# Group norm, dynamic 3x3 weights and a binary 3x3 convolution: three instructions moved in the order of ScalarE and VectorE

### What does this kernel compute?

```python
# _gn: group norm over 32 groups of 8 channels
# layer 0: weights that depend on the pixel
xn = _gn(x)
t = einsum('bchw,oc->bohw', xn, w1)                 # 256 -> 64 channels
t = relu(t * scale + (bn_beta - bn_mean * scale))   # scale = bn_gamma / sqrt(bn_var + 1e-5)
weight = einsum('bchw,oc->bohw', t, w2) + b2        # 9 taps x 16 groups of 16 channels
x = x + sum over the 9 taps k of weight[:, :, k] * patch_k(xn)   # patches of the padded xn
# layer 1: convolution with binary weights, 256 -> 256 channels, 3x3, padding 1
bin_w = mean(|w|) per output channel * sign(w)
x = x + conv3x3(_gn(x), bin_w)
```

### Which lines change?

Two places. On ScalarE, in block j = 1 the copy of the next block's second weight tile (`high(g, 1, ...)`) comes ahead of the block's `x1_piece` instead of after the pieces; and in all blocks of images after the second, piece 3 of the next image's x is summed in block 0 instead of block 1. On VectorE, from image 2 on, scale and bias of the x1 statistics are computed at the start of block 1, ahead of its first product, instead of behind it.

```diff
@@ ScalarE, step @@
                     if im.before and j == 1:
                         split(im.n - 1, 1 - im.parity, 0, 1)
                         split(im.n - 1, 1 - im.parity, 1, 0)
+                    if j == 1 and nxt:
+                        high(g, 1, (buf + 1) % 2)
                     if j >= 1 and im.here:
                         x1_piece(im.n, im.parity, j - 1)
                     if j < 5 and im.after and not second:
-                        for piece in ((0,1,2),(3,),(4,5),(6,7),())[j]:
+                        for piece in ((0, 1, 2, 3), (), (4, 5), (6, 7), ())[j]:
                             x_piece(im.n + 1, 1 - im.parity, piece)
                     if im.before and j > 1:
                         split(im.n - 1, 1 - im.parity, j, 1)
                     if j == 4 and im.after:
                         root(0, im.n + 1)
-                    if nxt:
+                    if j != 1 and nxt:
                         high(g, 1, (buf + 1) % 2)
@@ VectorE, step @@
                     g, buf_here = n * NB + j, (parity + j) % 2
+                    second = isinstance(n, int) and n == 1
+                    if j == 1 and im.before and not second:
+                        scale_and_bias(1, n - 1, 1 - parity)
                     if im.here:
                         dve.wait_ge(xn_ready, n * NB + min(j + 1, NB - 1) + 1)
                         products(g, parity, j, 0)
@@
-                    if j == 1 and im.before:
+                    if j == 1 and second:
                         scale_and_bias(1, n - 1, 1 - parity)
@@
-                    second = isinstance(n, int) and n == 1
```

### What did one profiled run look like?

The page is one execution under the profiler, slowest core; times in us unless marked ns, Lnnn a source line. Parts: engine busy times, 40 slices in busy tenths (PEclk is TensorE's granted clock), DMA queues, the critical chain, the costliest instruction groups (busy, mean ns, idle before and its releaser), DMA issues.

```text
span 2023.4 us, 32560 instructions
## 1 busy us (share of the span) xinstructions
PE 1970.7 (97%) x10820; PEld 959.8 (47%) x10820; DVE 1814.1 (90%) x2101; ACT 1241.6 (61%) x2120; POOL 1670.2 (83%) x792
## 2 busy tenths in 40 slices
PE   7969999999999999999999999999999999999999
PEld 3434444444444444444444444444444444444455
DVE  7998999998999989899998999989899998999866
ACT  6776575665757566575765757666575755745431
POOL 3799888888888888888888888888888888888861
PEclk9979999999999999999999999999999999999999
DMA  4100202011020200202011020200202021000001
GB/s 183 64 1 19 92 28 92 28 49 72 29 92 19 92 30 28 92 28 92 29 65 56 28 93 28 83 28 28 93 29 92 28 77 43 28 28 29 28 37 55
DMA packets 36149, 107.88 MB, mean 53 GB/s; under 512 B 2960, under 2 KB 30704, under 8 KB 31984
## 3 DMA queue, kind: packets, MB, share of 16 engines
q1 hardware_dynamic: 35952, 105.55, 13.6%
HBM read 54.16 MB, written 51.38 MB: 52 GB/s over the span
## 4 chain that ended last, share of the span: by engine, by line
PE 77%; DVE 11%; issue 6%; ACT 4%; POOL 1%; DMA 0%; DVEq 0%; SPq 0%; ACTq 0%; POOLq 0%
PE PS L1024 59%; PE PS L990 5%; PE PS L1005 4%; PE PS L979 3%; PE PS L1173 3%; DVE PROD L743 3%; ACT JUNK_X L464 2%; DVE WZ L778 2%; PE PS L1053 2%; DVE PROD L745 1%; DVE HL L786 1%; POOL X L435 1%; DVE T L771 1%; DVE PROD L747 1%; ACT PS L533 1%
## 5 line engine op out<-in xcount | busy, mean ns | idle before, releaser
L1024 PE MATMUL PS<-HL,CW 128*128 128x456 f16 (+1 forms) x7560 | 1547.0, 354 | 1.0
L435 POOL TENSOR_TENSOR X<-X,PROD 128x912 f32<-128x912 f32 x630 | 1337.9, 2124 | 89.2 <-POOL X L435 46.4
L1024 PEld LDWEIGHTS PS<-HL,CW 128*128 128x128 f16 x7560 | 708.9, 97 | 721.2 <-issue 75.1
L522 ACT ACTIVATE WH<-PS,B,MASK 96x456 f16<-96x456 f32 x336 | 243.7, 725 | 310.7 <-PE PS L990 308.3
L464 ACT ACTIVATE JUNK_X<-X 128x784 f16<-128x784 f32 (+1 forms) x464 | 410.9, 888 | 11.0 <-POOL X L435 10.6
L743 DVE TENSOR_TENSOR PROD<-PS,XN 128x2736 f32<-128x2736 f32 x112 | 336.6, 3005 | 56.5 <-PE PS L1005 38.0
L435 POOL TENSOR_TENSOR X<-PROD 128x912 f32<-128x912 f32 x105 | 223.5, 2129 | 156.6 <-DVE PROD L743 156.5
L750 DVE TENSOR_TENSOR PROD<-PS,XN 128x1824 f32<-128x1824 f32 x112 | 230.1, 2055 | 59.1 <-PE PS L1005 44.7
L511 ACT ACTIVATE T<-PS,BNF 64x228 f16<-64x228 f32 x224 | 120.3, 537 | 251.8 <-PE PS L979 248.7
L778 DVE SCALAR_TENSOR_TENSOR WZ<-PS,B,WH 96x456 f16<-96x456 f32 x336 | 228.4, 680 | 19.7 <-ACT WH L522 19.4
L745 DVE TENSOR_TENSOR PROD<-PS,XN 128x1824 f32<-128x1824 f32 x112 | 229.5, 2049 | 1.9 <-POOL X L435 1.9
(11 more groups left out here) (81 smaller groups left out, 986.9 us busy)
## 6 DMA issues: line engine op xcount, KB each, us to landing
out_dram<-X SPq DMA_DIRECT2D x111, 448.0 KB, 2.9
X<-x_dram SPq DMA_DIRECT2D x30, 1568.0 KB, 9.8
X<-x_dram SPq DMA_DIRECT2D x4, 784.0 KB, 6.5
X<-conv_w_dram SPq DMA_DIRECT2D x1, 2304.0 KB, 11.7
out_dram<-X SPq DMA_DIRECT2D x2, 224.0 KB, 1.9
X<-w2t_dram SPq DMA_DIRECT2D x1, 144.0 KB, 7.2
SEL<-sel_dram SPq DMA_DIRECT2D x1, 72.0 KB, 6.6
GAVG<-group_avg_dram SPq DMA_DIRECT2D x1, 64.0 KB, 8.0
```

What stands on the lines that cost most here:

```text
L435: pool.tensor_tensor(acc, PROD[:, 0, :, :] if i == 1 else acc, PROD[:, k, :, :], ALU.add).then_inc(added, 2 if i == 1 else 1)
L522: act.activation(WH[:, buf, :], PS[0:TPT * WROWS, WTILE, 0:WIDE], ACT.Identity, bias=B2[:, 2, i:i + 1], scale=MASK[:, :]).then_inc(high_re ...
L1024: ins = pe.matmul(PS[:, CONV + o, rows], CW[:, t, k, P * o:P * (o + 1)], HL[:, h, t, tap_of(b, k)][:, rows], start=first, stop=last)
```

### How long did it take before?

| | |
|---|---|
| time, median of 3 | 2026.3 us (2025.89 to 2028.23) |
| profiled execution | 2025.35 us, span 2023.4 us, mean granted clock 0.991 |
| TensorE matmuls (PE) | busy 1970.7 us, 97% |
| VectorE (DVE) | busy 1814.1 us, 90% |
| GpSimd (POOL) | busy 1670.2 us, 83% |
| ScalarE (ACT) | busy 1241.6 us, 61% |
| chain that ended last | PE 77%, DVE 11%, issue 6%, ACT 4%, POOL 1% |
| L464 on ACT | 464 instructions, 888 ns mean of one |

### What was predicted before the run?

TensorE was taken to bound the kernel; 14 images x 0.80 us = 11.2 us off 2026.3 gave 2015.1, and a little allowed for new waits made it 2016.0 us, range 2011.5 to 2023.5.

### Did it help?

The edit saved 0.86% of the run time.

| | before | after |
|---|---|---|
| time, median | 2027.13 us (2025.89 to 2028.23) | 2009.59 us (2009.08 to 2010.29) |
| ratio | | 0.9914, 95% interval 0.9897 to 0.9931 |
| span of the profiled execution | 2023.4 us | 2007.1 us |

The account below looks back on a forecast made before the run.

Parts of the forecast that it names:

- this wait: End of block 1: VectorE's 1.17 us wait for the copied weight tile should go, and with it TensorE's 0.80 us idle.
- the cap: Whole image: TensorE busy 119.70 of 120.70 us, so a new order can give back at most 1.0 us an image.
- Scale and bias: Block 1, VectorE: placed ahead, they make the product 0.9 to 1.1 us later, still before the broadcast at 984.82.
- The lead behind it: Block 1, behind the first product: VectorE is some 0.3 us earlier.
- The piece in block 0: Block 0, where ScalarE has slack: its later copy of the tile shifts VectorE by about 0.1 us.
- The number of images: 14 images have the new order: 14 x 0.80 = 11.2 us.
- new waits: Waits that take the freed place: a little allowed for them, from 2015.1 to 2016.0 us.
- The way to be slower: Block 1: late square root, product misses broadcast, TensorE stalls about 0.5 us in 14 images, giving 2033 us; slower chance 0.08.

### Why was the prediction right in its mechanism and wrong in its size?

**The main cause.** At the end of block 1, in images 2 to 14, ScalarE copied the weight tile behind two pieces of sums (3.6 us); VectorE waited 1.17 us for it, fell behind, and TensorE stood in block 2, which cost 1.22 us an image. Moving the copy ahead of the pieces, and nothing else, took the image from 121.11 to 119.88 us and the kernel from 2026.16 to 2012.08 us. The forecast named this wait, and it was right. It gave the gain to the two ScalarE moves together, and either is enough: with the copy put back behind the pieces the kernel took 2009.45 us, with the piece put back in block 1 it took 2008.51 us (the kernel before took 2026.68 us beside them), and the image stayed at 119.7 us in both. Each of the two removes the wait in the other's absence, beside the move on VectorE; the piece's move with neither of the others was not tried.

**The step that failed: the cap.** The prediction read TensorE as busy for 119.70 of 120.70 us and said that a new order can give back at most the 1.0 us in which it idles, of which it counted 0.80 us; the image became 1.39 us shorter. The stretch itself was 0.4 us short of a whole image, which is 121.11 us, but the gap between busy and elapsed is 1.0 us in the whole image too. What was wrong is that busy time was taken for work. A matmul's record is 354 ns long, yet eighteen of them in a fed stream take 3.64 us together, 193 ns from start to start, so 0.16 us of each record lies over the next one. Where TensorE waits, that overlap is lost, and the busy sum grows by it. The ends of these records are modelled by the profile and their starts are not, so the loss is read from the starts. The places, from TensorE's starts before and after:

| place | from start to start, before | after | lost | gap in the records before it |
|---|---|---|---|---|
| block 1, weight tile behind eight matmuls | 1.74 | 1.57 | 0.17 | 0.02 |
| block 2, its third weight tile to the second broadcast | 3.00 | 2.75 | 0.25 | 0.15 |
| block 2, that broadcast to the convolution's next matmul | 0.45 | 0.30 | 0.15 | 0.08 |
| block 2, from there to the weight tile | 2.23 | 1.41 | 0.82 | 0.65 |
| sum | | | 1.39 | 0.90 |

The first and the last place wait for a WZ of VectorE, the second for its first product, the third for the low half of x1 that it writes behind that product (L786, until 1002.46; the convolution goes on at 1002.52). At each of the four places the gap is 0.07 to 0.17 us smaller than the loss, and the two small gaps carry no idle time in brackets, so that only 0.80 us was there to be read. Over a whole image the sum of busy time fell from 120.10 to 119.61 us with the same matmuls: those 0.49 us are the rest. The experiments bear it out at both ends. With scale and bias put back the image was 0.16 us longer with a gap of 0.01 us in the records. With one more piece summed ahead of the copy, so that it came 1.68 us later, the image was 1.68 us longer, while the idle time rose by only 1.51 us. The right price stood in the trace of the kernel before: its last image has no such wait, and its block 2 took 16.62 us (first broadcasts at 1844.37 and 1860.99) against 17.85 us in the others, 1.23 us less. The Trainium skill, page "TensorE: Matmul & The Clock Gate", section "Part 2: What happens when you issue a matmul", says that a matmul's drain overlaps the fill of the next and that an isolated one cannot hide it; this trace agrees as far as modelled ends can, with 354 ns for one and 193 ns from start to start. The Trainium skill, page "Perfetto Trace Analysis", section "Identifying the Most-Contended Engine", warns that matmul busy share is a bad measure of how near TensorE is to its limit. The warning fits: here the busy time was 0.5 us an image too high before the change, and that is where the cap came from. The reason that the page gives, that pipelined instructions look smaller in the trace, does not: here a record is longer than the step from one start to the next.

**Scale and bias.** The forecast said the first product would come 0.9 to 1.1 us later and still end before the broadcast that needs it. It started 1.62 us after the block's broadcast instead of 0.66 us, that is 0.96 us later, and ended 0.42 us before the broadcast (978.26, 978.68). The lead behind it was put at 0.3 us and was 0.17 to 0.18 us. The forecast gave it no term in its sum, and it was worth 0.17 us an image, because the WZ in block 1 came just late enough to cost the overlap. Alone it took the kernel from 2026.68 to 2025.13 us, ratio 0.9989 (0.9979 to 0.9998).

**The piece in block 0.** With one more piece summed in block 0, the later copy there was expected to shift VectorE by 0.1 us. The copy started 0.3 us later to TensorE's broadcast, and VectorE's WZ did not shift: 1.44 us ahead of the broadcast before (978.33, 979.77), 1.45 us after.

**The number of images.** The forecast multiplied by 14, for images 2 to 15. The last image has no image after it, so ScalarE sums no piece of x in its block 1, and its block 2 took 16.62 us before as well. So block 2 gave 13 x 1.22 us. Block 1 gave 0.17 us in twelve images, and 0.28 us in each of the last two (16.92 us before, 16.64 us after; why more is open). Together that is 18.5 us, and from the first broadcast of image 2 to the end the two profiled executions differ by just that, 1787.6 - 1769.1 us. The medians differ by 17.5 us; the first two images vary by up to 2 us from one execution to the next. With these sizes the forecast would have been 2026.3 - 18.5 = 2007.8 us; instead it took 14 x 0.80 = 11.2 us and gave 0.9 us back for new waits, of which none showed in images 2 to 15.

**The way to be slower**, a late square root that makes the product miss its broadcast, did not come: on the changed kernel's time axis the square root ended at 973.85, VectorE waited 0.27 us for it, and the product still ended 0.42 us ahead of the broadcast.

### What carries over to other kernels?

The idle time in front of a matmul is not the price of the wait that caused it. Compare a matmul's recorded duration with the distance between starts in a fed stretch, and expect up to that difference on top at each place that waits (here 0.07 to 0.17 us each). Better, compare the same block where it runs freely: the last image's block 2 had the right 1.23 us in it before anything was changed. Where one engine copies what another waits for, put the copy ahead of the sums that nobody awaits; moving a sum away did as well here, and both together gave no more than one.

### What did the runs show of the hardware that was not expected?

TensorE's granted clock can differ between executions in the first 130 us, with the same code. Image 0, block 5, in the kernel before and in the changed one (elapsed time, busy times, then the granted clock):

```profile
91.00:105.00 14.00, 12.26 (x55) 5.76 (x49) 12.94 (x16) 10.84 (x18) 12.54 (x7) 1.00 0.22 95
```

```profile
91.40:107.00 15.60, 13.86 (x55) 6.60 (x51) 12.89 (x16) 10.79 (x18) 12.48 (x7) 0.89 0.20 86
```

The same 55 matmuls took 1.6 us more at a mean of 0.89 between the levels of 1.2 and 2.4 GHz. From this block's first broadcast to the next block's, six of the eight profiled executions took 13.57 or 13.58 us at full clock. Two took 15.22 us (the changed kernel) and 15.27 us (the one with one more piece ahead of the copy), both at 0.89. None of the edits reaches image 0, whose blocks have code of their own. In the two executions above TensorE had sat idle 1.21 us ahead of a broadcast of that block and then 0.53 or 0.54 us ahead of a weight tile, so these waits do not tell them apart; why only one fell is open. These 1.6 us and a first broadcast 0.43 us later are most of the reason why the spans of the two profiled executions differ by 16.3 us and not by 18.5 us.
